# Weighted expert outputs scattered to token order during the tiles, and three shared groups ahead of them

### What is the reference?

```python
B, S, H = (2, 128, 256)          # of its own setup; here x is 16 x 128 x 256
E, K = (8, 2)
I, IS = 176, 704
def _L1_ffn_ref(x, gate_w, w_gate, w_up, w_down, sw_gate, sw_up, sw_down, shared_gate_w):
    logits = jnp.einsum('bsh,eh->bse', x, gate_w)
    probs = jax.nn.softmax(logits, axis=-1)
    top_w, top_i = jax.lax.top_k(probs, K)
    top_w = top_w / jnp.sum(top_w, axis=-1, keepdims=True)
    combine = jnp.einsum('bsk,bske->bse', top_w, jax.nn.one_hot(top_i, E, dtype=x.dtype))
    h = jax.nn.silu(jnp.einsum('bsh,ehi->besi', x, w_gate)) * jnp.einsum('bsh,ehi->besi', x, w_up)
    expert_out = jnp.einsum('besi,eih->besh', h, w_down)
    moe_out = jnp.einsum('besh,bse->bsh', expert_out, combine)
    shared_out = (jax.nn.silu(x @ sw_gate) * (x @ sw_up)) @ sw_down
    return moe_out + shared_out * jax.nn.sigmoid(x @ shared_gate_w)
# x = x + tanh(g_ffn[1]) * _L1_ffn_ref(layernorm(x), ...)
```

### What does the change do?

Each scattered row now carries two more numbers, the row of the pair in token order (slots) and its weight. VectorE multiplies a tile's output by the weight as it takes it from PSUM, and GpSimd scatters the tile at once to token order; padding rows go to spare rows behind. Four plain DMAs, one for each group of batches, load the outputs, and VectorE adds them. The 32 scatters of x are in two passes with a wait for the first to land between them. Three shared groups stand ahead of the tiles and one behind; the tile loads run four ahead and are no longer interleaved with writes. The routing takes the two largest logits by two maxima instead of comparing all pairs, and TensorE's rank matmuls sum the batches before each. The zero fill of the sorted list has an extra DMA for the spare row numbers.

```diff
 NT = B * P * TOP // P + E - 1
-AHEAD = 3
-RING = 8
-LEAD = 2
+ROW = D + 4
+KEPT = 8
+AHEAD = 4
+LEAD = 3
+LOWEST = -3.0e38
 EPS = 1e-5
 ROUND = 1.5 * 2.0 ** 23
...
         hpT = first([2, 4, P], F16)
-        ys = first([2, D])
...
-        rows = first([B, 2 * D], F16)
+        ys = first([AHEAD, D])
+        rows_at = first.at
+        rows = first([B, ROW])
+        first.at = rows_at
+        ye = first([2, GROUP, TOP, D])
         second = Arena("second_arena", 2 * WGU)
         w1 = second([2, INNER])
...
+        row_scr = nc.dram_tensor("row_scratch", (B, P, D), F32).ap()
+        sort_scr = nc.dram_tensor("sort_scratch", (NT * P, ROW), F32).ap()
+        y_scr = nc.dram_tensor("y_scratch", (B * P * TOP + NT * P, D), F32).ap()
         psXt = [bank[u].bitcast(F16)[:, 0:512] for u in range(2)]
         psHt = [bank[2 + u].bitcast(F16)[:, 0:512] for u in range(2)]
...
+        def slot_of(t):
+
+            return xs[:, t % KEPT, D:D + 1].bitcast(I32)
+
+        def weight_of(t):
+            return xs[:, t % KEPT, D + 1:D + 2]
 
...
-            sp.dma_start(sort_scr.rearrange("(t p) n -> p t n", p=P),
-                         zrow[:, :].unsqueeze(1).to_broadcast([P, NT, 2 * D])).then_inc(s_zero, 16)
+            sp.dma_start(sort_scr[:, D:ROW], a["spare"]).then_inc(s_zero, 16)
+            sp.dma_start(sort_scr[:, 0:D].rearrange("(t p) n -> p t n", p=P),
+                         zrow[:, :].unsqueeze(1).to_broadcast([P, NT, D])).then_inc(s_zero, 16)
 
             sp.wait_ge(s_xB, B)
...
                 if t >= AHEAD:
                     sp.wait_ge(s_xt, t - AHEAD + 1)
-                sp.dma_start(xs[:, t % AHEAD, :], sort_scr[t * P:t * P + P, :])\
+                if t >= KEPT:
+                    sp.wait_ge(s_yw[t % AHEAD], 16 * ((t - KEPT) // AHEAD + 1))
+                sp.dma_start(xs[:, t % KEPT, :], sort_scr[t * P:t * P + P, :])\
                   .then_inc(s_xl[t % AHEAD], 16)
 
-            def write_tile(t):
-                sp.wait_ge(s_yts, t + 1)
-                sp.dma_start(y_scr[t * P:t * P + P, :], ys[:, t % 2, :]).then_inc(s_yw[t % 2], 16)
+            def load_outputs(g):
+                if g >= 2:
+                    sp.wait_ge(s_xE, TOP * (g - 1))
+                first = g * GROUP * P * TOP
+                sp.dma_start(ye[:, g % 2, :, :, :].rearrange("p b k n -> p b (k n)"),
+                             y_scr[first:first + GROUP * P * TOP, :]
+                             .rearrange("(b s k) n -> s b (k n)", b=GROUP, k=TOP))\
+                  .then_inc(s_ye[g % 2], 16)
 
             sp.wait_ge(s_wlo, 8)
             for odd in range(2):
                 sp.wait_ge(s_xw[odd], 16 * B // 2)
-            sp.dma_start(rows[:, :, :], row_scr.rearrange("b s n -> s b n")).then_inc(s_rl, 16)
+            sp.dma_start(rows[:, :, 0:D], row_scr.rearrange("b s n -> s b n")).then_inc(s_rl, 16)
             sp.wait_ge(s_sort, 16 * B * TOP)
-            for t in range(NT + 5):
-                if t < NT:
-                    load_tile(t)
-                if t >= 5:
-                    write_tile(t - 5)
+            for t in range(NT):
+                load_tile(t)
+            for u in range(AHEAD):
+                sp.wait_ge(s_yw[u], 16 * ((NT - 1 - u) // AHEAD + 1))
+            for g in range(NG):
+                load_outputs(g)
 
             for g in range(NG):
                 sp.wait_ge(s_yD, g + 1)
-                sp.wait_ge(s_xE, TOP * (g * GROUP + GROUP))
+                sp.wait_ge(s_xE, TOP * (g + 1))
                 sp.dma_start(out[GROUP * g:GROUP * g + GROUP].rearrange("b s d -> s b d"),
                              x_all[:, GROUP * g:GROUP * g + GROUP, :]).then_inc(s_out, 16)
...
+            pool.wait_ge(s_rl, 16)
             pool.wait_ge(s_rt, RT_POSITIONS)
-            pool.wait_ge(s_zero, 16)
-            pool.wait_ge(s_rl, 16)
-            for b in range(B):
-                for k in range(TOP):
+            pool.wait_ge(s_zero, 32)
+            for k in range(TOP):
+                if k:
+                    pool.wait_ge(s_sort, 16 * B * k)
+                for n, (what, dt) in enumerate(((slots, I32), (cf, F32))):
+                    ins = nc.gpsimd.tensor_copy(
+                        rows[:, :, D + n:D + n + 1].bitcast(dt)
+                        .rearrange("p b n -> p (b n)"), what[:, k, :])
+                ins.then_inc(s_pads, 1)
+                pool.wait_ge(s_pads, 3 + k)
+                for b in range(B):
                     pool.indirect_dma_start(sort_scr, at_row(b, k), rows[:, b, :], None)\
                         .then_inc(s_sort, 16)
 
-            for odd in range(2):
-                pool.wait_ge(s_yw[odd], 16 * ((NT + 1 - odd) // 2))
-            for b in range(B):
-                if b >= RING:
-                    pool.wait_ge(s_xE, TOP * (b - RING) + TOP)
-                for k in range(TOP):
-                    pool.indirect_dma_start(ye[:, b % RING, k, :], None, y_scr, at_row(b, k))\
-                        .then_inc(s_ye[b // GROUP % 2], 16)
+            for t in range(NT):
+                pool.wait_ge(s_yts, t + 1)
+                pool.indirect_dma_start(y_scr, bass.IndirectOffsetOnAxis(ap=slot_of(t), axis=0),
+                                        ys[:, t % AHEAD, :], None).then_inc(s_yw[t % AHEAD], 16)
 
...
-                    ins = nc.tensor.matmul(psRank[:, w * P:w * P + P], lowb[:, w, :],
-                                           chosen[:, :, :].rearrange("p b e -> p (b e)"),
-                                           start=True, stop=True)
+                flat = lambda t: t.rearrange("p b e -> p (b e)")
+                nc.tensor.matmul(psRank[:, 0:(B + 1) * E], lowb[:, 0, :], flat(chosen[:, :, :]),
+                                 start=True, stop=False, skip_group_check=True)
+                for b in range(B):
+                    later = B - b
+                    ins = nc.tensor.matmul(psRank[:, (b + 1) * E:(B + 1) * E]
+                                           .rearrange("p (b e) -> p b e", b=later), lowb[:, 1, :],
+                                           chosen[:, b:b + 1, :].to_broadcast([P, later, E]),
+                                           start=False, stop=(b == B - 1), skip_group_check=True)
                 ins.then_inc(s_rank, 1)
 
...
+                    if n == 2:
                         ranks()
                     if n - 2 >= first:
...
                     ins = nc.tensor.transpose(psXt[t % 2][:, c * P:c * P + P],
-                                              xs[:, t % AHEAD, c * P:c * P + P], identh[:, :])
+                                              xs[:, t % KEPT, 0:D].bitcast(F16)[:, c * P:c * P + P],
+                                              identh[:, :])
...
+            def choose():
+
                 dve.wait_ge(s_lgs, B)
-                u(nc.vector.tensor_reduce(den[:, :], l8, AX.X, ALU.max))
+                ranked = order[:, :].unsqueeze(1).to_broadcast([P, B, E])
+                for k, logits in enumerate((l8, rest[:, :, :])):
+                    top, last = best[:, k, :], best[:, 2 + k, :]
+                    u(nc.vector.tensor_reduce(top, logits, AX.X, ALU.max))
+                    u.wait()
+                    u(tt(keys[:, :, :], logits, wide(top), ALU.is_equal))
+                    u.wait()
+                    u(tt(keys[:, :, :], keys[:, :, :], ranked, ALU.mult))
+                    u.wait()
+                    u(nc.vector.tensor_reduce(last, keys[:, :, :], AX.X, ALU.max))
+                    u.wait()
+                    u(tt(pick[:, k, :, :], keys[:, :, :], wide(last), ALU.is_equal))
+                    u.wait()
+                    if k == 0:
+                        u(nc.vector.scalar_tensor_tensor(rest[:, :, :], pick[:, 0, :, :], LOWEST, l8,
+                                                         ALU.mult, ALU.add))
+                        u.wait()
+                tt(chosen[:, 0:B, :], pick[:, 0, :, :], pick[:, 1, :, :], ALU.add).then_inc(s_rt, 1)
+                tt(best[:, 1, :], best[:, 1, :], best[:, 0, :], ALU.subtract).then_inc(s_rt, 1)
...
+            def coefficients():
+
+                dve.wait_ge(s_rta, 1)
+                flat = lambda t: t.rearrange("p k b -> p (k b)")
+                u(ts(flat(cinv[:, :, :]), flat(cf[:, 1:TOP + 1, :]), 1.0, None, ALU.add))
                 u.wait()
...
+                u(nc.vector.reciprocal(flat(cinv[:, :, :]), flat(cinv[:, :, :])))
                 u.wait()
...
+                u(ts(flat(cinv[:, :, :]), flat(cinv[:, :, :]), tg[:, 3:4], wsc[:, 5:6],
                      ALU.mult, ALU.mult))
                 u.wait()
-
-            def first_rows():
+                u(tt(cf[:, 1, :], cf[:, 1, :], cinv[:, 0, :], ALU.mult))
+                u(nc.vector.tensor_copy(cf[:, 0, :], cinv[:, 0, :]))
+                u(nc.vector.tensor_copy(cf[:, TOP, :], cinv[:, 1, :]))
+                u.wait()
+
+            def tiles_of_experts():
...
+                whole = scan8[:, 0, E:2 * E]
```

(141 more changed lines are left out.)

72 lines of the change are left out of this document (29 added, 43 removed).

### What did one profiled run look like?

The page is one execution under the profiler, slowest core; times in us unless marked ns, Lnnn a source line. Parts: engine busy times, 40 slices in busy tenths (PEclk is TensorE's granted clock), DMA queues, the critical chain, the costliest instruction groups (busy, mean ns, idle before and its releaser), DMA issues.

```text
span 735.4 us, 15910 instructions
## 1 busy us (share of the span) xinstructions
PE 586.3 (80%) x4760; PEld 357.1 (49%) x4766; DVE 549.3 (75%) x1237; ACT 393.4 (53%) x792; POOL 287.2 (39%) x383
## 2 busy tenths in 40 slices
PE   2459889987989878467768998997696599999946
PEld 1224334343434433144447997883354376675524
DVE  2797899997999988699984887887643255554645
ACT  1217676765677767469972334663132366663302
POOL 2634566665576624312220122553177100003760
PEclk9968999999999999679998999998999699999979
DMA  8623666655666542298001121214022234332450
GB/s 301 197 84 114 194 194 185 186 166 173 171 205 175 158 141 71 91 403 288 0 1 44 51 65 44 65 51 143 8 97 97 87 109 122 114 119 82 128 150 29
DMA packets 76774, 93.82 MB, mean 128 GB/s; under 512 B 9634, under 2 KB 66338, under 8 KB 76066
## 3 DMA queue, kind: packets, MB, share of 16 engines
q1 hardware_dynamic: 66402, 70.91, 30.6%
q0 software_dynamic: 9984, 21.03, 8.8%
q10 hardware_dynamic: 320, 1.05, 0.4%
HBM read 53.07 MB, written 40.63 MB: 127 GB/s over the span
## 4 chain that ended last, share of the span: by engine, by line
PE 32%; issue 18%; DVE 16%; POOL 13%; DMA 13%; ACT 7%; SPq 1%; POOLq 0%; DVEq 0%; ACTq 0%
DMA fourth_arena<-o_scratch 6%; PE pair L1536 5%; POOL sort_scratch L832 4%; PE pair L1372 4%; DVE nmax L1648 3%; POOL first_arena L841 3%; PE bank L1560 3%; ACT third_arena L969 2%; PE pair L1398 2%; PE pair L1524 2%; PE bank L1383 2%; ACT third_arena L957 2%; DMA o_scratch<-first_arena 2%; DVE fourth_arena L1638 2%; DMA first_arena<-sort_scratch 2%
## 5 line engine op out<-in xcount | busy, mean ns | idle before, releaser
L879 ACT ACTIVATE first_arena<-pair 128x512 f32<-128x512 f32 x256 | 138.1, 592 | 61.7 <-PE pair L1166 60.4
L1648 DVE TENSOR_REDUCE nmax<-pair 128x4 f32<-128x1024 f32 x128 | 153.1, 1209 | 18.2 <-PE pair L1174 17.6
L1166 PE MATMUL pair<-first_arena 64*128 64x256 bf16 x512 | 87.2, 281 | 13.3 <-DMA first_arena<-nmT 4.4
L1174 PE MATMUL pair<-first_arena 64*128 64x256 bf16 x512 | 86.0, 290 | 6.7 <-DMA first_arena<-qk_scratch 5.7
L1216 PE MATMUL bank<-first_arena 128*32 128x256 f32 x1024 | 83.9, 400 | 2.3 <-ACT first_arena L886 1.7
L841 POOL DMA_INDIRECT first_arena<-y_scratch,pos x32 | 32.3, 1008 | 108.4 <-DMA y_scratch<-first_arena 98.9
L1166 PEld LDWEIGHTS pair<-first_arena 64*128 64x128 bf16 x512 | 35.8, 96 | 64.8 <-ACT first_arena L879 24.1
L1493 PE MATMUL pair<-first_arena,third_arena 128*128 128x256 f16 (+1 forms) x288 | 37.9, 285 | 20.6 <-DVE third_arena L2196 20.6
L1071 ACT ACTIVATE third_arena<-pair,wsc 128x512 f32<-128x512 f32 (+1 forms) x24 | 16.5, 688 | 67.6 <-PE pair L1478 67.6
L2229 DVE SCALAR_TENSOR_TENSOR first_arena<-pair,wsc,first_arena 128x176 f32<-128x176 f32 x39 | 15.6, 401 | 47.7 <-ACT first_arena L1100 47.7
L699 POOL TENSOR_TENSOR fourth_arena<-fourth_arena 128x256 f32<-128x256 f32 x31 | 22.4, 721 | 73.5 <-DVE fourth_arena L1638 73.5
(11 more groups left out here) (241 smaller groups left out, 1449.0 us busy)
## 6 DMA issues: line engine op xcount, KB each, us to landing
first_arena<-qk_scratch SPq DMA_DIRECT2D x16, 1024.0 KB, 5.1
qk_scratch<-third_arena SPq DMA_DIRECT2D x64, 192.0 KB, 3.3
o_scratch<-first_arena POOLq DMA_DIRECT2D x16, 512.0 KB, 3.2
sort_scratch<-zrow SPq DMA_DIRECT2D x1, 4992.0 KB, 34.4
first_arena<-sort_scratch SPq DMA_DIRECT2D x39, 128.0 KB, 2.2
y_scratch<-first_arena SPq DMA_DIRECT2D x39, 128.0 KB, 1.7
first_arena<-in_wgu SPq DMA_DIRECT2D x1, 4224.0 KB
fourth_arena<-o_scratch POOLq DMA_DIRECT2D x32, 128.0 KB, 4.0
```

The lines of the kernel that those rows point to most:

```text
L879: nc.scalar.activation(pT[:, h % 8, :], psST[h % 2][:, :], ACT.Exp, scale=float(HD) ** -0.5).then_inc(s_exp, 1)
L1166: return nc.tensor.matmul(psST[hf][:, c * D:c * D + D], stk[rows, at.four, 1, s, c * P:c * P + P], stk[rows, at.four, 0, s, :], start=True ...
L1174: return nc.tensor.matmul(psS[s % 2][:, hf * 512 + j * D:hf * 512 + j * D + D], stk[rows, at.four, 0, h, c * P:c * P + P], stk[rows, at.fo ...
L1648: nc.vector.tensor_reduce(nmax[:, at.odd, i, c, :, 2 * j:2 * j + 2], psS[n % 2][:, :].rearrange("p (f h m) -> p f h m", f=2, h=2), AX.X, A ...
```

### How fast was the old version?

| | before |
|---|---|
| time, median of 3 runs | 738.65 us (735.47 to 740.26) |
| time of the profiled execution | 737.21 us |
| its span in the profile | 735.4 us |
| TensorE busy (share of the span) | 586.3 us (80%) |
| VectorE busy | 549.3 us (75%) |
| ScalarE busy | 393.4 us (53%) |
| GpSimd busy | 287.2 us (39%) |
| granted TensorE clock, mean over the span | 0.933 |

### Faster or slower?

Change in run time: -4.7%.

| | before | after |
|---|---|---|
| time, median of 4 runs | 737.75 us (735.47 to 740.26) | 703.91 us (701.18 to 706.45) |
| span of the profiled execution | 735.4 us | 699.4 us |
| TensorE, idle between first shared group and end of the last | 12.3 + 9.5 us and smaller ones | no gap over 2.5 us |
| granted TensorE clock, mean over the span | 0.933 | 0.953 |

The ratio after to before is 0.9533, 95% interval 0.95 to 0.9565: 33.8 us faster. The part ahead of the experts is the same in these two traces: the first matmul of the shared groups starts at 506.8 us before and at 506.9 after. All that was won lies behind it. In the traces of the experiments that first matmul starts at 507.3 to 509.4 us, though nothing in front of it was changed, so there stages are best compared by counting from it.

What follows compares the result with a forecast made beforehand. A chain of hand-overs from 509.7 us: three shared groups (72 us, plus 1 for rank matmuls) to 583, tiles 91 to 674, last group 24, addition 4, end 5: span 707 us; with the span-to-time offset 711 us, range 702 to 722.

Steps and rivals of the forecast that it cites:

- the predicted span of 707 us: Whole profiled execution after the change: 707 us, 28 less than 735.4.
- The 509.7: Start of the shared groups in the kernel before, from which three groups were counted to end at 583 us.
- The 24 us: Cost of one shared group: 54.8 us for two less 5.5, and 60.3 less 9.5 for two behind the tiles.
- the routing's stall: In the first two shared groups before: 5.5 us of routing wait and slow restart, subtracted to get a group's cost.
- The scatters of x: Ahead of the tiles: land near 575 us as before, now hidden behind the three shared groups.
- the forecast 5: Between the scatter passes: barrier, 2.4 us landing and copies return the some 5 us the shorter routing saves.
- The tiles: Behind three shared groups: start 6 us later, take about 91 us with fewer waits for rows, end at 674 us.
- keep up with the tiles: GpSimd during the tiles: 1.3 us to issue a scatter, under a tile's 2.4 us; four buffers cover the landing.
- The way to slower that the prediction named: Output scatters in series with landings, 1.3 + 2.4 us per tile: 39 tiles 144 us, time about 764; slower 0.03.
- The last group: Shared group behind the tiles: 24 us, nearly covering the four loads of outputs.
- the last addition ahead of the last hidden piece: In the last group: the last addition's place ahead of the last hidden piece adds 4 us.
- The end: Behind the last group: 5 us to the end of the kernel.

### Why was the prediction right, and 7 us too long?

The main cause of the outcome, 737.75 to 703.91 us (ratio 0.9533), is that TensorE no longer waits for GpSimd's 32-fold transfers at either end of the tiles: 12.3 us ahead of them and 9.5 us in the groups behind. The 5.5 us for which it waited for the routing are gone as well. Two runs show how the two ends depend on each other. With three shared groups ahead of the tiles as the only change, the kernel before took 738.87 us, ratio 0.9992: the gathers began 11.6 us later, counted from the first shared matmul, and VectorE waited for them up to the end. With two groups ahead and all else changed it took 718.18 us, ratio 0.9724, with 16.7 us of waiting ahead of the tiles. With the new routing alone it took 731.47 us, ratio 0.9903. In steps, each by differences of ratio: routing about 7 us; the output scatters, with the plain loads and the SyncE list that come with them, about 13 more; the third group on top of these about 14 more, but 0.6 us, less than its interval, by itself. The last is the interaction: work moved ahead counts only once the gathers behind the tiles are gone. The 13 us were not measured without the new routing.

Point by point, against the predicted span of 707 us where the trace has 699.4:

- The shared groups were said to start at 509.7 us and to cost 24 us each, with 1 us more for the rank matmuls, three of them ending at 583. They start at 506.9, as in the kernel before at 506.8, and end at 578.7. The 509.7 is where a view that starts at 510 us cuts into a run of matmuls (it is not among the rows shown), not where the stage begins. This is the largest slip, worth 2.8 us; the length, 71.8 us and not 73, made another 1.5 with the rounding. That the length came out so near is in part luck. The 24 us came from the same late start: from 506.8 the same subtraction, 57.7 less the 5.5 us wait and 1.3 of slow restart, gives 25.4 us a group, and so do the two groups behind the tiles, 60.3 less 9.5, which were put down as 24. Both hold smaller waits for VectorE as well. Three such groups would have ended at 584. In the changed kernel a group without such waits takes 22.8 us (from the low part of one, at 535.8, to that of the next, at 558.6), and the first takes longer, as its first two runs of six matmuls take 2.72 and 2.44 us and later ones 1.46. The sum had the routing's stall gone without giving a reason; it is gone, also in the run with the new routing alone.
- The scatters of x were said to land near 575 us and be hidden; the last was issued by 569.4. The shorter routing gave 5 us, and the barrier between the passes took about 2 us, from the end of one scatter at 546.6 to the start of the next at 548.8, less than the forecast 5. That did not move the end, since TensorE was busy until 578.7.
- The tiles were said to take 91 us; they took 89.2, where before they took 93.2. The prediction gave this to four loads ahead and to a SyncE list without writes. The runs separate the two: with loads three ahead, the changed kernel took 704.79 us and its tiles the same 86.7 us as four ahead took (86.6), from first row turn to last hidden turn; with the writes of the outputs moved from SyncE to GpSimd, the kernel before, at 737.95 us no faster (ratio 0.9995), lost its waits for rows at the old depth and its tiles went from 90.7 to 88.5 us by the same count. So it was the order of the list, not the depth; four ahead with the writes left between the loads was not run. Of the rest of the difference, 1.9 us from 88.5 to 86.6, the restart makes 1.3: behind the 12.3 us wait the third tile's turn came 6.0 us after the first's, and in the changed kernel 4.7 us.
- GpSimd was said to keep up with the tiles. It did: 0.96 us to an output scatter, a tile each 2.2 us, and a wait of over 1 us for the next tile for all but the last three. The way to slower that the prediction named, each scatter in series with its landing, did not happen. The Trainium skill (Perfetto Trace Analysis, DMA Instruction — SWDGE (GPSIMD)) says that the profiled interval of a DMA issued by GpSimd ends when the descriptors are made, not when the data has moved. Here too the engine is free after 0.96 us. The landings of the output scatters can be read in the run with two groups ahead, 2.4 to 3.4 us after the issue with a median of 2.6, and those of x have a median of 2.5 in the changed kernel. The page DMA: Bandwidth & Descriptors of the Trainium skill (Anatomy of one DMA) has 2.0 us and the bytes at 436 GB/s for a DMA from GpSimd, which for 128 KB is an estimate of 2.3 us, a little under these medians.
- The last group was said to take 24 us and 4 for the last addition ahead of the last hidden piece. It took 26.5. Of these 3.8 are waits for VectorE, 1.4 us behind the third addition and 2.5 behind the last one, which itself waited 0.86 us for its load; so the addition's cost was right, and the group itself, 22.7 us and not 24, was too dear.
- The end, 5 us from the last shared matmul, was right: 5.0.

The parts that were too dear add up: 4.3 ahead of the tiles, 1.8 in them, 1.5 behind, 7.6 in all, and every error in the span was to the same side. The prediction added 4 us from span to time, and the profiled execution has 1.8; but this execution, at 701.18 us, was also the fastest of the four, 2.7 us under their median. So the 7.1 us between 711 and 703.91 are 7.6 and 2.2 less 2.7.

### What carries over to other kernels?

Where an engine fetches results piece by piece only after a stage is complete, send each result to its final place as it is made: in this kernel the engine that would gather had been idle for the whole stage. Do that first; filling the wait ahead of the stage with work from behind it paid nothing (0.9992) while the gathers still set the end, and 14 us once they were gone. Keep a prefetching queue free of writes that wait for results: the order of that list, not the number of loads ahead, made the reader wait. Where the profile names no releaser for a wait, look up in the kernel what the engine waits for at that point and find its end on the other engine's timeline. And count a stage from its first instruction, not from where a window cuts into it.

### What did the runs show of the hardware that was not expected?

A plain write of one tile's output, 128 KB, landed 1.7 us after its issue in the median when SyncE issued it and 1.9 when GpSimd did, but single ones took much longer: the longest among the tiles took 3.4 us in the kernel before, 3.7 with three groups ahead as the only change (738.87 us) and 3.9 with the writes issued by GpSimd as the only change (737.95 us). Whether this costs anything depends on which write it is. Near the end of the tiles, with two output buffers, it stopped VectorE for 2.40 and 3.05 us, TensorE for 2.56 and 3.07 us, and delayed the gathers; for the 3.4 us one in the kernel before nothing waited. Behind those gaps TensorE also restarts slowly: from 671 to 674 us, with the writes on GpSimd, the granted clock was 0.50, and six matmuls took 2.72 us in place of 1.46. The 2.2 us won in the tiles were fully given back there, so a stage's saving is not the kernel's until the time shows it.
